# Where the first weights of both aggregations and the first tiles of the second projection are made

### Which function is being tuned?

```python
def reference(...):
    edge_index = jnp.stack([src, dst])
    xn = _layernorm(x, axis=-1)                       # 1250 x 768
    x = x + gnn(xn, edge_index, ...) + mix(xn, ...)    # two graph attention layers; random-feature attention
    x = x + ffn(_layernorm(x, axis=-1), ...)           # 32 experts, 2 of 4 groups and 2 of 8 experts in each
    return x

def _gat_layer(x, src, dst, W, a_src, a_dst, bias, concat):
    h = (x @ W).reshape(N, H, C)
    al_s = jnp.einsum('nhc,hc->nh', h, a_src)
    al_d = jnp.einsum('nhc,hc->nh', h, a_dst)
    e = jax.nn.leaky_relu(al_s[src] + al_d[dst], 0.2)
    m = jax.ops.segment_max(e, dst, num_segments=N)
    ex = jnp.exp(e - m[dst])
    denom = jax.ops.segment_sum(ex, dst, num_segments=N)
    alpha = ex / (denom[dst] + 1e-16)
    out = jax.ops.segment_sum(h[src] * alpha[:, :, None], dst, num_segments=N)
    ...
# gnn: h = elu(layer with 4 heads of 512), then a layer with 1 head of 768; 41250 edges with the loops of x's own list
```

### Which lines change?

Buffers of the two aggregations (rows, scores, weights, counts) are placed where they can be written while the projection in front still runs; some take the space of buffers that this projection has done with. The weights of tiles 0 and 1 of the first aggregation are made in the last two pairs of the first projection, the weights of tile 0 of the second aggregation at the end of the second projection, and the first pair of tiles of the second projection is loaded under the last head of the first aggregation. In the second projection the maxima are taken sooner, and the transposes of the row of maxima stand after the third `third` product instead of before the last. The heads of the first aggregation, of which the middle two were a loop, are written out.

```diff
--- before.py
+++ after.py
+
+    def __init__(self, cx, wide, rest):
+        square = lambda a: a.rearrange("p (t d) -> p t d", d=P)
+        self.rows = [wide[:, 0:2 * N].rearrange("p (r n) -> p r n", n=N)]
+        self.cnt = [square(wide[0:P, (2 + b) * N:(3 + b) * N]) for b in range(2)]
+        self.u = square(wide[0:P, 4 * N:5 * N])
+        self.e = [square(rest[0:P, b * N:(b + 1) * N]) for b in range(2)]
+        self.wt = [square(rest[0:P, (2 + b) * N:(3 + b) * N]) for b in range(2)]
+        self.e_ready, self.exp_done, self.w_ready = (cx.sem("gat1_" + s) for s in ("e_ready", "exp_done", "w_ready"))
+        self.rows_loaded = [cx.sem(f"gat1_rows_loaded{b}") for b in range(2)]
+        self.c_loaded = [cx.sem(f"gat1_c_loaded{b}") for b in range(2)]
 
 
...
@@ -899,22 +919,32 @@
                     load_w(2)
             sp.wait_ge(p3_done, 2 * HT)
             load_w(3)
+            sp.wait_ge(maxed, H1 * NT)
+            sp.wait_ge(copied, NT)
+            sp.dma_start(gat.rows[0][:, 0, :], alT_dram[H1, :].partition_broadcast(128)).then_inc(gat.rows_loaded[0], 16)
+            for t in range(2):
+                sp.wait_ge(c_stores[t], 16 * (NT // 2))
+            sp.wait_ge(mask_stores[0], 16 * (NT // 2))
+            for t in range(2):
+                rows_dma(sp, gat.cnt[t], c_dram[t, :, :].rearrange("p (t d) -> p t d", d=P), gat.c_loaded[t])
             sp.wait_ge(m_copied, 3)
             sp.dma_start(mT_dram, mT).then_inc(m_stored, 16)
             sp.wait_ge(m_stored, 16)
+            sp.dma_start(gat.rows[0][:, 1, :], mT_dram[0, :].partition_broadcast(128)).then_inc(gat.rows_loaded[0], 16)
 
         @block.gpsimd
         def _(pool):
             pool.memset(large[:], BIG).then_inc(consts, 1)
-            pool.memset(h[:, 0:H1 - 1, :, C1:C1 + 1], 1.0)
+            for hd in range(H1 - 1):
+                pool.memset(h[hd][:, :, C1:C1 + 1], 1.0)
             for t in range(NT):
                 b = t % 2
                 pool.wait_ge(masked, t + 1)
-                pool.dma_start(mask_dram[t, :, :], mk[b][:]).then_inc(mask_stores[b], 16)
...
@@ -986,15 +1016,45 @@
             dve.tensor_tensor(S4[:], xnT[:, HK:KD, 0:TOK], S2[:], ALU.subtract).then_inc(s_ready, 1)
             dve.wait_ge(al_turned, 1)
             dve.tensor_copy(al[:], T[0][0:P, 0:NT * J].rearrange("p (t j) -> p t j", j=J)).then_inc(al_kept, 1)
+            def logits(t):
+                step(dve.tensor_tensor(gat.u, al[:, :, 0:1].to_broadcast([P, NT, P]),
+                                       gat.rows[0][0:P, 0:1, t * P:(t + 1) * P].to_broadcast([P, NT, P]), ALU.add))
+                step(dve.scalar_tensor_tensor(gat.u, gat.u, SLOPE, gat.u, ALU.mult, ALU.max))
+
+            def scores(t):
+                dve.tensor_tensor(gat.e[t], gat.u, gat.rows[0][0:P, 1:2, t * P:(t + 1) * P].to_broadcast([P, NT, P]),
+                                  ALU.subtract).then_inc(gat.e_ready, 1)
+
+            def weights(t):
+                dve.wait_ge(gat.exp_done, t + 1)
+                dve.wait_ge(gat.c_loaded[t], 32)
+                dve.tensor_tensor(gat.wt[t], gat.e[t], gat.cnt[t], ALU.mult).then_inc(gat.w_ready, 1)
+
             for n in range(PAIRS):
                 hd, i = n // HT, n % HT
                 tile_of(n, c11, p2_done, 0, 0, Y2)
                 some_largest(n, 0)
+                if n == PAIRS - 1:
+                    dve.wait_ge(gat.e_ready, 1)
+                    logits(1)
+                    scores(1)
                 tile_of(n, c22, p5_done, 1, 1, Y5)
                 dve.wait_ge(c22, n + 1)
                 tile_of(n, c21, p4_done, 1, 0, Y4)
                 some_largest(n, 1)
+                if n == PAIRS - 2:
+                    for b in range(2):
+                        dve.wait_ge(mask_stores[b], 16 * (NT // 2))
+                    dve.wait_ge(al_kept, 1)
+                    dve.wait_ge(gat.rows_loaded[0], 32)
+                    logits(0)
+                if n == PAIRS - 1:
+                    weights(0)
                 tile_of(n, c12, p3_done, 0, 1, Y5)
+                if n == PAIRS - 2:
+                    scores(0)
+                if n == PAIRS - 1:
+                    weights(1)
                 if i >= 1 and hd + 1 < H1:
                     weight_sum(hd + 1, i - 1)
                 if n == MAX_PAIR - 1:
@@ -1020,7 +1080,7 @@
                 if t >= 2:
                     act.wait_ge(maxed, H1 * (t - 1))
                     act.wait_ge(mask_stores[b], 16 * (t // 2))
-                act.activation(mk[b][:], ct[b][:], ACT.Relu, scale=-BIG, bias=large[:]).then_inc(masked, 1)
+                act.activation(mk[b], ct[b], ACT.Relu, scale=-BIG, bias=large[:]).then_inc(masked, 1)
 
             def keep_counts(t):
                 b = t % 2
@@ -1050,6 +1110,10 @@
                 for t in range(NT):
                     if turn_pair(t) == n:
                         keep_counts(t)
+                if n == PAIRS - 1:
+                    for t in range(2):
+                        act.wait_ge(gat.e_ready, t + 1)
+                        act.activation(gat.e[t], gat.e[t], ACT.Exp).then_inc(gat.exp_done, 1)
...
@@ -1181,13 +1241,10 @@
         T = [pb(nc, st, f"gat1_T{b}", [128, 4, P]) for b in range(2)]
         block = st.enter_context(nc.Block(no_gpsimd_drain=True))
 
-        def heads(eng, body):
-
-            body(0, 0, True, False)
-            with eng.Fori(0, H1 // 2 - 1) as i:
-                body(i * 2 + 1, 1, False, False)
-                body(i * 2 + 2, 0, False, False)
-            body(H1 - 1, 1, False, True)
+        def heads(body):
+
+            for hd in range(H1):
+                body(hd, hd % 2, hd == 0, hd == H1 - 1)
 
         @block.sync
         def _(sp):
@@ -1199,20 +1256,21 @@
                 sp.dma_start(rows[b][:, 1, :], mT_dram[bass.ds(hd, 1), :].partition_broadcast(128)
                              ).then_inc(rows_loaded[b], 16)
 
-            load_rows(0, 0)
-
             def body(hd, b, first, last):
                 if not last:
                     if not first:
                         sp.wait_ge(e_ready, hd * NT)
                     load_rows(hd + 1, 1 - b)
-                for t in range(NT):
-                    sp.wait_ge(w_ready, hd * NT + (t + 1))
+                for t in range(2 if first else 0, NT):
+                    sp.wait_ge(w_ready, hd * NT + (t - 1))
                     rows_dma(sp, cnt[t % 2], c_dram[t, :, :].rearrange("p (t d) -> p t d", d=P), c_loaded[t % 2])
-                    if first and t % 2 == 1 and t // 2 < KF // 4:
-                        load_second_weights(sp, t // 2, W2, w2, w2_loaded)
-
-            heads(sp, body)
+                    if first and t % 2 == 0:
+                        load_second_weights(sp, t // 2 - 1, W2, w2, w2_loaded)
+                    if last and t in (6, 7):
...
@@ -1458,6 +1493,8 @@
             load_sums(4)
             for t in range(4, NT):
                 rows_dma(sp, x1[:, t, :], x1_dram[t * P:(t + 1) * P, :], x_loaded)
+            sp.wait_ge(maxed, NT)
+            rows_dma(sp, cnt0, c_dram[0, :, :].rearrange("p (t d) -> p t d", d=P), c_loaded)
 
         @block.gpsimd
...
@@ -1519,31 +1556,55 @@
                     row_sums_kept(n + 1)
                 tile_of(n, c21, p4_done, 1, 0, Y4, C(n, 1, 1), 3)
 
-            tile_of(0, c22, p5_done, 1, 1, X[0], C(0, 1, 1), 0)
+            def c22_of(n):
+                tile_of(n, c22, p5_done, 1, 1, X[n % 2], C(n, 1, 1), 0)
+
+            def c12_of(n):
+                tile_of(n, c12, p3_done, 0, 1, X[n % 2], C(n, 0, 1), 0)
+
+            c22_of(0)
             for j in range(3):
                 dve.wait_ge(turned, j + 1)
                 dve.tensor_copy(alT[:, 4 * j * P:(4 * j + width[j]) * P],
                                 T[j][:, 0:width[j], :].rearrange("p t d -> p (t d)")).then_inc(copied, 1)
-            tile_of(1, c22, p5_done, 1, 1, X[1], C(1, 1, 1), 0)
-            tile_of(0, c12, p3_done, 0, 1, X[0], C(0, 0, 1), 0)
+            c22_of(1)
             dve.wait_ge(row_loaded, 16)
             dve.wait_ge(mask_loaded, 32 * NT)
             largest(0)
-            for n in range(1, HT - 1):
-                tile_of(n + 1, c22, p5_done, 1, 1, X[(n + 1) % 2], C(n + 1, 1, 1), 0)
-                for t in range(3 * n - 2, 3 * n + 1):
-                    largest(t)
-                if n == HT - 2:
-                    dve.wait_ge(maxed, NT)
-                    dve.wait_ge(c21, HT)
-                    step(dve.tensor_tensor(big[:], big[:], al2[:, :, 1], ALU.add))
-                    dve.scalar_tensor_tensor(m[:], big[:], SLOPE, big[:], ALU.mult, ALU.max).then_inc(m_ready, 1)
-                tile_of(n, c12, p3_done, 0, 1, X[n % 2], C(n, 0, 1), 0)
+            c12_of(0)
+            for t in (1, 2):
+                largest(t)
+            c22_of(2)
+            for t in (3, 4, 5):
+                largest(t)
+            c12_of(1)
+            for t in (6, 7):
+                largest(t)
+            c22_of(3)
```

(117 more changed lines are left out.)

105 lines of the change are left out of this document (46 added, 59 removed).

### Where does the old version spend its time?

The page is one execution under the profiler, slowest core; times in us unless marked ns, Lnnn a source line. Parts: engine busy times, 40 slices in busy tenths (PEclk is TensorE's granted clock), DMA queues, the critical chain, the costliest instruction groups (busy, mean ns, idle before and its releaser), DMA issues. The chain is left out here.

```text
span 2123.0 us, 32341 instructions
## 1 busy us (share of the span) xinstructions
PE 1987.4 (94%) x9921; PEld 1466.9 (69%) x9922; DVE 1170.1 (55%) x2548; ACT 447.3 (21%) x822; POOL 192.3 (9%) x179
## 2 busy tenths in 40 slices
PE   4999899999989996999999799979987999999998
PEld 3666566666648885888888655536655777777776
DVE  6666346662566653888888542165864333433343
ACT  3222212222012311222222100003421222222222
POOL 0000000000000000000000000010001323333232
PEclk9999999998999998999999999989996999999999
DMA  7000220003543524532433244532325888899654
GB/s 257 17 19 16 91 106 19 20 20 102 200 147 119 160 75 134 184 120 88 136 97 93 88 152 152 185 96 86 126 64 209 253 247 234 241 286 285 189 132 83
DMA packets 81193, 282.79 MB, mean 133 GB/s; under 512 B 11690, under 2 KB 32226, under 8 KB 71491
## 3 DMA queue, kind: packets, MB, share of 16 engines
q1 hardware_dynamic: 59282, 211.66, 29.9%
q0 software_dynamic: 14848, 56.18, 11.0%
q10 hardware_dynamic: 6960, 13.62, 1.8%
HBM read 217.43 MB, written 63.99 MB: 133 GB/s over the span
## 5 line engine op out<-in xcount | busy, mean ns | idle before, releaser
L1344 PE MATMUL gat_Z<-h,gat_wt 125*125 125x256 f32 (+1 forms) x1600 | 354.6, 380 | 18.1 <-DVE gat_wt L1260 18.1
L1344 PEld LDWEIGHTS gat_Z<-h,gat_wt 125*125 125x125 f32 x1600 | 297.3, 188 | 64.0 <-DVE gat_wt L1260 18.5
L746 PE MATMUL mix_G<-mix_w,xnT 128*125 128x384 f32 x720 | 243.0, 488 | 0.0
L746 PEld LDWEIGHTS mix_G<-mix_w,xnT 128*125 128x125 f32 x720 | 133.2, 189 | 85.2 <-issue 2.7
L2108 PE MATMUL gat_Z<-h,gat_wt 125*125 125x384 f32 (+1 forms) x400 | 135.5, 496 | 13.1 <-DVE gat_wt L1847 13.1
L2348 DVE TENSOR_SCALAR ex_idS<-ex_ids 128x1 int32 x52 | 8.0, 153 | 211.2 <-DMA out_rows<-ex_y,ex_idS 211.2
L2108 PEld LDWEIGHTS gat_Z<-h,gat_wt 125*125 125x125 f32 x400 | 75.0, 191 | 66.8 <-DVE gat_wt L1847 13.8
L2435 PE MATMUL ex_PH<-ex_xT,w_and_experts 128*128 128x128 f32 x936 | 113.3, 281 | 1.7 <-issue 0.7
L2435 PE MATMUL ex_PH<-ex_xT,ex_w 128*128 128x128 f32 x936 | 111.0, 277 | 0.5 <-issue 0.3
L2435 PEld LDWEIGHTS ex_PH<-ex_xT,w_and_experts 128*128 128x128 f32 x936 | 108.7, 195 | 2.7 <-issue 2.6
L2445 PE MATMUL ex_PY<-w_and_experts,ex_hT 128*128 128x384 f32 x312 | 107.3, 494 | 1.5 <-ACT ex_hT L2382 1.4
(11 more groups left out here) (351 smaller groups left out, 2943.8 us busy)
## 6 DMA issues: line engine op xcount, KB each, us to landing
w_and_experts<-in_L_ffn_W SPq DMA_DIRECT2D x32, 1152.0 KB
ex_w<-in_L_ffn_W SPq DMA_DIRECT2D x32, 1152.0 KB, 8.7
gat_cnt<-c_dram SPq DMA_DIRECT2D x50, 546.9 KB
h1T_dram<-gat_oT ACTq DMA_DIRECT2D x40, 250.0 KB
gat2p_hT<-h1T_dram SPq DMA_DIRECT2D x10, 1000.0 KB, 5.7
mix_w<-in_L_mix_qkv_w SPq DMA_DIRECT2D x6, 1152.0 KB, 12.3
ct_dram<-mix_count_out SPq DMA_DIRECT2D x40, 157.0 KB, 2.1
mix_w_slice<-in_L_gnn_W SPq DMA_DIRECT2D x6, 1024.0 KB, 11.6
```

The lines of the kernel that those rows point to most:

```text
L746: last = pe.matmul(G[c][:], xnT[:, k, t * P:(t + 1) * P], w[:, k, c, :], start=(k == 0), stop=(k == KD - 1))
L1344: last = pe.matmul(Z[b][j][:], wt[b][:, s, :], h[0:P, bass.ds(hd, 1), s, j * HC:(j + 1) * HC + j], start=(s == 0), stop=(s == NT - 1))
```

### What were the times without the change?

| what | before |
|---|---|
| time, median of 3 runs | 2126.8 us (2122.75 to 2128.13) |
| profiled execution, its own time | 2124.75 us |
| its span | 2123.0 us |
| TensorE busy | 1987.4 us (94%) |
| VectorE busy | 1170.1 us (55%) |
| ScalarE busy | 447.3 us (21%) |
| granted clock of TensorE, mean | 0.97 |
| aggregation matmuls of the first layer (L1344) | 354.6 us |
| aggregation matmuls of the second layer (L2108) | 135.5 us |

### Did it help?

The edit saved 1.7% of the run time.

| | before | after |
|---|---|---|
| median | 2126.85 us (2122.75 to 2128.13, 4 runs) | 2090.25 us (2089.26 to 2091.64, 4 runs) |
| profiled execution, its span | 2124.75 us, 2123.0 us | 2089.26 us, 2087.5 us |
| TensorE busy | 1987.4 us | 1987.3 us |
| granted clock, mean | 0.97 | 0.976 |

The ratio is 0.9832, 95% interval 0.9815 to 0.9849: by the medians 36.6 us less. TensorE's work is the same; what went is time in which it stood still.

A forecast was written before the change was run, and what follows sets the result against it. The prediction took TensorE to bound every stage touched and summed three boundary gains, 12 + 6 + 12 = 30 us, so 2126.8 - 30 = 2097 us. It gave 8 times in 10 between 2087 and 2108 us.

The forecast's parts named there:

- three waits of 18.1, 10.3 and 13.1 us: TensorE's only breaks in the stages touched, at three stage boundaries, all on the path; the change attacks them.
- First boundary: Last product to first aggregation matmul: 18.1 us wait, about 1.5 us stays, stage ends some 5 us later; gain 12 us.
- the return to full clock: After the wait into the first aggregation, TensorE's clock (0.65 in that stretch) may cost less; no size given.
- Second boundary: Into the second projection: the load's 10.3 us lose about 7; low clock stays, weight sums just in time; gain 6 us.
- Third boundary: Into the second aggregation: 13.1 us shrink to the stage change, clock returns about 2.5, maxima cost 1 to 2; gain 12 us.
- The loss from the maxima: In the second projection, the rearranged maxima hold up the products by 1 to 2 us.
- The stages behind pass the gain on: Behind the third boundary the stages are bound by TensorE and pass the gain on, with no loss counted.
- Written-out heads could add 36 us: First aggregation's middle two heads: code fetch or new waits costing 1.8 us per tile, giving about 2133 us; slower 0.03.
- Sum 30 us, 2097 us: Whole kernel: gains of 12, 6 and 12 us at the three boundaries, taken from 2126.8 us.

### Why was the prediction right, and which term was mis-sized?

The main cause of the outcome is that TensorE, which sets the end of these stages, no longer waits for inputs at three stage boundaries: into the first aggregation, into the second projection and into the second aggregation. From the last transposes or products to the next stage's first matmul the trace shows 11.1, 7.0 and 12.0 us less, 30.1 us of the 35.5 us between the two profiled spans. With only the first aggregation's weights of tiles 0 and 1 made behind the barrier again the kernel took 2102.1 us. With only the first pair of tiles of the second projection loaded behind its barrier again it took 2097.75, with only the second aggregation's first weights and the order of the maxima put back 2106.01, and with all three put back 2119.37, against 2090.25 us with the change and 2121 to 2127 us before.

- *TensorE is busy without a break except in three waits of 18.1, 10.3 and 13.1 us, and all lie on the path.* Right for the three: each came back when the loads and passes of its boundary alone were put back (18.0, 11.7 and 12.9 us), and the two other boundaries stayed short. They were not the only breaks: TensorE also waited 2.8 us for the last transposes of the first aggregation and 5.2 and 1.7 us at the routing's sums, and these waits stayed as long.
- *First boundary: the row of maxima arrives near 816 us, VectorE's eight passes for the weights of two tiles make the stage end some 5 us later, a gain of 12 us.* Right in mechanism and nearly in size: 815.23 us; VectorE's last instruction of the stage ended at 829.85 instead of 825.40 us in a stage that ran 0.7 us ahead, so 5.15 us later; 11.1 us gained. With the passes of the second tile left behind the barrier the kernel took 2084.08 us, 6.2 us less than the changed one. The hope that the return to full clock might cost less failed: the clock was still 0.50 from 832 to 834 us, and the aggregation took 364.0 us against 364.3. The Trainium skill ("VectorE: DVE Perf Modes", the section on the TRN2 errata) gives (N + 151) / 0.96 ns for a float32 tensor_tensor; an estimate by that formula for a pass of 1250 elements is 1459 ns, and the trace agrees with 1.46 us.
- *Second boundary: the load's 10.3 us lose about 7, the low clock and the weight sums hold it to 6 us.* Right: 7.0 us at the boundary and 0.4 us given back behind it, 6.6 us. TensorE waited for none of the weight sums.
- *Third boundary: the wait shrinks to the stage change, 2.5 us of low clock come back, 1 to 2 us are lost to the new order of the maxima, 12 us in all.* This is the mis-sized term. The boundary alone gave 12.0 us. The clock stayed at 1.00 behind it, and from its first to its last matmul the second aggregation took 149.5 us instead of 152.2, so 2.7 us came back. The loss from the maxima was real where it arose, TensorE waited 2.2 us for an addition, 1.5 us more than in that place before; but the products took 51.9 us to the last one against 52.0, as two of three later waits of 0.7 us and one of 0.4 us for the transposes were gone. So the term was 14.8 us. Most of what it was off by is the loss of 1 to 2 us, which did not come.
- *The stages behind pass the gain on.* Not wholly, and this step failed by 2.0 us that the sum put at nothing. From the last matmul of the second aggregation to the routing's first sum TensorE took 16.5 us instead of 14.5: the clock fell at 1549 us, while TensorE was at work, where it had fallen at 1588 us in the kernel before, in a wait. With only the second aggregation's weights and the order of the maxima put back this took 14.5 us again; with only the load of the first pair put back, the clock came back for the last work in front of the sums, and it took 15.4 us. The Trainium skill ("TensorE: Matmul & The Clock Gate", Part 1) says that the gate's window runs free of the kernel, so that the number of matmuls at the low clock differs from run to run of one kernel; the traces agree, not here but at the first logit products, where the clock stayed at 0.50 for about 4.5 us in one profile of the unchanged kernel and 3.2 us in the other.
- *Written-out heads could add 36 us.* They added nothing: the 40 tiles of the first aggregation took 364.3 us before and 364.0 after.
- *Sum 30 us, 2097 us.* Up to the first expert product the trace shows 1620.5 - 1589.0 = 31.5 us, and against the second profile of the unchanged kernel, counted from the first logit product, 30.2 us. That this is so close to 30 is in part luck: 2.8 us too little at the third boundary and 2.0 us lost in the routing nearly cancel. The rest of the 36.6 us is mostly not the change: a second profile of the unchanged kernel had its experts in 499.6 us instead of 502.5, and in two later series of 13 runs each it took 2122.27 and 2123.2 us in the median instead of 2126.85, which is 32.0 and 33.0 us above the changed kernel.

### What carries over to other kernels?

A wait at a stage boundary is worth most of its length when the engine that waits is the one that sets the end on both sides; what stays is the barrier and what the moved work costs in the stage ahead (here 41.5 us of waits gave 30.1 us). Find the longest wait of that engine at each barrier and ask what could be made or loaded ahead of it. Bring forward only what the first instruction needs: here the weights of tile 0 were enough, and tile 1's passes in VectorE's order ahead of the last additions cost 6.3 us by the trace. Compare kernels by the lengths of their stretches between the same instructions, since medians of one kernel differed by up to 5.7 us between series.

### What did the hardware show that was not expected?

- The granted clock lags what TensorE does. In the kernel with the change TensorE stopped at about 822.9 us, and the clock was 1.00 until about 825, just when the last product of the first projection began; it returned to 1.00 at 828.5 us, as the product had ended, and fell to 0.50 again at 832 us, with the aggregation already running, until 835.3 us. So a wait of 2.15 us and the next one of 3.27 us were each followed by low clock in the work behind them. With only the weights of tile 0 made early, one gap of 2.38 us passed at 1.00 throughout. In the kernel before the clock fell some 5 us after TensorE had stopped (824.9 and 829.8 us).
- The expert stage of one unchanged kernel took 502.5 us and 499.6 us in two executions. TensorE's waits for gathered rows (`ex_X`) were 5.7 us in the first and 2.5 us in the second. That does not explain the length in general: with the load of the first pair put back behind the barrier they were 6.6 us in an expert stage of 499.2 us. The cause stays open.
- The start, up to the first logit product, which the change does not touch, took 610.5 to 614.7 us in the eight profiles.
- A barrier alone costs TensorE 1.1 us at its shortest here, into the second aggregation, and 3.4 us into the second projection, where the kernel waits for the last stores of the stage in front: the last one was issued at 1200.21 us, took about 2.0 us to land, and TensorE went on at 1202.95 us.
